# Another order of turns on five queues, with more constant products on TensorE

**Trace summary.** One profiled execution on the slowest core, in us unless ns is written; L12 is line 12 of the kernel. 1 busy time (PEld: TensorE's weight loads), 2 busy tenths in 40 slices (PEclk: granted clock), 3 DMA queues, 4 the chain that ended last, 5 costly groups with the idle time before them and its releaser, 6 DMA issues.

```text
span 3147.3 us, 59446 instructions
## 1 busy us (share of the span) xinstructions
PE 3047.3 (97%) x23003; PEld 2126.0 (68%) x23034; DVE 2202.2 (70%) x7047; ACT 1670.7 (53%) x3346; POOL 653.2 (21%) x788
## 2 busy tenths in 40 slices
PE   8999999999999999999999999999999999999999
PEld 5676676666667676666767666676666766667776
DVE  3466767767677776767777677776777777676654
ACT  1335546554665646456464655645465465545534
POOL 0011303113131221213122130312313031121312
PEclk9999999999999999999999999999999999999999
DMA  3000000000000000000000000000000000000000
GB/s 127 18 8 15 1 24 1 25 1 5 21 1 24 1 11 14 1 24 1 24 1 11 15 1 24 1 25 1 4 21 1 24 1 8 1 5 5 2 8 5
DMA packets 28761, 40.48 MB, mean 13 GB/s; under 512 B 1344, under 2 KB 17728, under 8 KB 28224
## 3 DMA queue, kind: packets, MB, share of 16 engines
q1 hardware_dynamic: 28480, 36.67, 3.6%
HBM read 28.28 MB, written 4.19 MB: 10 GB/s over the span
## 4 chain that ended last, share of the span: by engine, by line
PE 68%; DVE 16%; ACT 11%; issue 3%; POOL 2%; another core or an unknown queue 0%; DVEq 0%
PE ps L455 55%; ACT scratch L1096 8%; PE ps L933 6%; DVE scratch L1922 3%; DVE scratch L1424 3%; PE ps L1088 2%; DVE scratch L1418 2%; DVE xn L1421 2%; PE ps L462 2%; DVE stats L1436 1%; ACT L1096 1%; POOL rstd L2131 1%; PE ps L599 1%; ACT adjf L1096 1%; DVE x_in_ln L1421 1%
## 5 line engine op out<-in xcount | busy, mean ns | idle before, releaser
L1096 ACT ACTIVATE scratch<-scratch 128x512 f32<-128x512 f32 (+4 forms) x832 | 569.3, 691 | 132.7 <-DVE scratch L1922 108.2
L455 PE MATMUL ps<-scratch 128*128 128x128 f32 (+6 forms) x4608 | 533.7, 378 | 10.2 <-DVE scratch L1814 5.4
L455 PEld LDWEIGHTS ps<-weights_sb,scratch 128*128 128x128 f32 (+3 forms) x3840 | 451.9, 182 | 131.6 <-issue 104.3
L2153 POOL TENSOR_SCALAR scratch<-scratch 128x512 f32<-128x512 f32 x512 | 362.1, 723 | 759.3 <-DVE scratch L1929 758.6
L455 PE MATMUL ps<-weights_sb,scratch 128*128 128x128 f32 (+3 forms) x3840 | 492.5, 276 | 3.2 <-DVE scratch L1576 2.8
L1096 ACT ACTIVATE scratch<-ps,weights_sb 128x512 f32<-128x512 f32 x368 | 253.2, 688 | 410.0 <-PE ps L455 409.8
L455 PE MATMUL ps<-xT,weights_sb 128*128 128x512 f32 x864 | 439.6, 603 | 2.6 <-DVE scratch L1814 0.4
L455 PEld LDWEIGHTS ps<-scratch 128*128 128x128 f32 (+5 forms) x4608 | 333.9, 159 | 146.6 <-issue 71.0
L1922 DVE CUSTOM_DVE_ANT_0 scratch<-ps,nomask 128x512 f32<-128x512 f32 x512 | 333.3, 682 | 24.7 <-PE ps L455 24.7
L933 PEld LDWEIGHTS ps<-weights_sb,scratch 128*128 128x128 f32 x2048 | 226.1, 141 | 173.8 <-issue 126.5
L2131 POOL TENSOR_TENSOR rstd<-ve,minus_half 128x4 f32<-128x4 f32 x112 | 125.0, 1117 | 936.1 <-DVE ve L1421 936.1
(11 more groups left out here) (174 smaller groups left out, 4613.1 us busy)
## 6 DMA issues: line engine op xcount, KB each, us to landing
adj<-adj SPq DMA_DIRECT2D x16, 1024.0 KB, 5.4
weights_sb<-weights SPq DMA_DIRECT2D x1, 4605.0 KB, 21.7
x_in<-x SPq DMA_DIRECT2D x16, 256.0 KB, 3.1
scratch<-scratch SPq DMA_DIRECT2D x32, 128.0 KB, 2.3
out<-x SPq DMA_DIRECT2D x16, 256.0 KB, 2.3
scratch<-raw SPq DMA_DIRECT2D x1, 1645.0 KB, 11.3
weights_sb<-weights SPq DMA_DIRECT2D x1, 499.0 KB, 5.5
scratch<-raw SPq DMA_DIRECT2D x1, 384.0 KB, 4.3
```

The lines of the kernel that those rows point to most:

```text
L455: return pe.matmul(o, lhsT, rhs, start=start, stop=stop, **k)
L1096: return act.activation(o, a, func, **k)
L2153: pool.tensor_scalar(p, p, cut(g, G3_RI + n, 1), 1.0, ALU.mult, ALU.mult).then_inc(s["att_p"], 1)
```

**Old kernel.**

| what | value |
|---|---|
| time, median of 3 runs | 3150.63 us (3149.83 to 3150.64) |
| span of the profiled execution | 3147.3 us |
| VectorE busy | 2202.2 us (70%) |
| ScalarE busy | 1670.7 us (53%) |
| GpSimd busy | 653.2 us (21%) |
| chain that ended last | TensorE 68%, VectorE 16%, ScalarE 11%, issue 3%, GpSimd 2% |

**Computes.**

```python
x = x + _L0_gnn_ref(_layernorm(x), adj, ...)   # 3 GRU steps over A^T (h W)
x = x + _L0_ffn_ref(_layernorm(x), ...)        # 8 experts, top 2
x = x + _L1_gnn_ref(_layernorm(x), adj, ...)   # masked additive attention
x = x + _L1_ffn_ref(_layernorm(x), ...)        # 8 heads, 64 slices
x = x + _L2_gnn_ref(_layernorm(x), adj, ...)   # mean over neighbours
x = x + _L2_ffn_ref(_layernorm(x), ...)        # state-space block, 4 chunks of 128
x = x + _L3_gnn_ref(_layernorm(x), adj, ...)   # 2 layers of masked attention, 4 heads
x = x + _L3_ffn_ref(_layernorm(x), ...)        # 255 of 512 rows through an MLP of 512
```

**Modification.** The turns of every lane are as many as before in every string; their order differs on all five engines. The digits in TensorE's strings, each a pair of constant products, change in place and number: 187 to 302, 359 to 507, 72 to 179, 263 to 391 and 413 to 471 in the five strings. No other line changes. The diff shows SyncE's strings and, of each other engine, the third string, which is run 13 times.

```diff
@@ -76,68 +76,74 @@
 SP_TURNS = (
-    ("eala"),
+    ("aela"),
     ("el"),
-    ("lael"),
-    ("lelal"),
+    ("leal"),
+    ("lllea"),
     ("l"),
 )
 PE_TURNS = (
...
-    ("l777777lllla77llaeeee7777777aa77777laalllllllllalaeeallllelleeeleeeleeeeeeleeleelleeeaeeeeeaeelllleeleelleleee"
-     "eeleeeeeeeleealeeelalaalleeeealeealelaallaelllleaelealelelell666llellll66666lllleeaee77777leallealalllaleealel"
-     "llallelleeleeelallaellellelllleellelleaaeeelllleallleeeeleeeeeellll777777777777777777777777777777777777777lll"),
...
+    ("7la77777llll777777777lela7777777777777777777777aleleaeall77777llelllallaae1111a777777777777777777lllelleeeleee"
+     "leleeeee77eleeleeelleeaeeeeaeeelllleeelleleleeeeleee77eee7eal7777ee777leeela333333l4aaleleeealeealealallaellll"
+     "eael333333elaelleell444444llellll4444444lllleaeee77777777lea7777llelaal44444lla1leelae3lllall1elleeleeela3ll4a"
+     "el4lell44elllleellelleaaeeeellll777a77l7777eleee7leeleeeellll7777777777777777777777777777777777777777l7l7l"),
...
 ACT_TURNS = (
...
-    ("llllalallllleeellllllllaeeeeeeeeeleeeaeeleealeeelllllallallleleelllleeaeeleeeeleeelellaallllllelelallleallllle"
-     "llelellleelellellalllellaeeleealllelelllll"),
...
+    ("lllalllalllleeeeellllllalleeeeeeeealeeeeleaeleeellllalllallleleelllleeaeeleeeeeleelellalllallleleallllalellell"
+     "lleellellelelelllallellleealeeallelellllll"),
...
 DVE_TURNS = (
...
-    ("laellealleeeeellllleelaaaeaaeeallllllllllalllllelleaeleeellellleeleeeeellaellealellallelellealllleealelllleele"
-     "ellelllllllaeeleelellaealllllllllaeeeeeeeaaelllllelleelllllleelelleleellelelelaeelelellllleeelellealealeeaeell"
-     "elllalaeeeel"),
...
+    ("lealallelaeeeeaelllllaleeeaaelellllllllalellllllellaeeeaeelellelleeeealalleelleelallllelaellellalleelellllelee"
+     "ellellllllaleelelleaealellllelllalleeeeeeaaelllllelleellllleelellelleelellelelaeelelellllleeeelllealealeeaeell"
+     "elllalaeeele"),
...
 POOL_TURNS = (
...
-    ("llalelllllllellllllllllllellelllelleleellllllllle"),
...
+    ("lallelllllllellllllllllllelllelelllleeellllllllle"),
...
```

More of the change, by code:

```diff
@@ L85 @@
 PE_TURNS = (
[L86 to L95, removed]
@@ L96 @@
-    ("l777777lllla77llaeeee7777777aa77777laalllllllllalaeeallllelleeeleeeleeeeeeleeleelleeeaeeeeeaeelllleeleelleleee"
-     "eeleeeeeeeleealeeelalaalleeeealeealelaallaelllleaelealelelell666llellll66666lllleeaee77777leallealalllaleealel"
-     "llallelleeleeelallaellellelllleellelleaaeeelllleallleeeeleeeeeellll777777777777777777777777777777777777777lll"),
[L99 to L108, removed]
+    ("7777777777777777777777777777777777777777pppppp22222222222222222a111111111a1111111111aaaap1111aap1111a111111111"
+     "aa11111111111111111111111ap111a1111111111aaaa1111111111aa6666666666a666666666aa77777777777777777777777a7777777"
+     "77a7777777777aaaa7777777777aa7777777777a777777777aa77777777777777777777777a77777777777777777777777777777777777"
+     "77e7e7e7e7777777777e"),
@@ new lines @@
+    ("e777777777777777777777e77777aeee7eeeaeee77eee77eaeeeee77eaeeeeeaeaeeeeeaeee77eeeaeeeaeee7ea7777777eeeeea777777"
+     "777777777777777777777777777e7e7e7e7777aee777ea77777777777777aaaae7777777777ea7e777777777ea7eeeea77777777777777"
+     "777777aa777777777777777777777777e7e7e7e777777777e7777777ea777777777aeeaea777777777777777ea7eeeeea7777777777777"
+     "777777ea7ea7ee777ea777e77777777777e7777777777eeeeaa7777777777777777777777e7e7e7e7777aee7eeee777777777777777777"
+     "7777777777777777777777l7l7l7l777777777llllee7e7eallea777777777777777777777lalel77777l77777llalll1laal111111aa1"
+     "11111111111111111allllelleelleeeeaeeelleeleleee77eeeae7eelellleeeleeeleeleleeeeeleeeaeee7ealeeeleealaaal444lle"
+     "ee1e1111l1eele3333alall1ealllleleal33ealelellellelllla444lllleaeee7777lea7777llaela3lll111111111la1leellalelll"
+     "lealeeeeela3ll444444e4l44l4444l4lellleleellelleaaeeeellll7777al777777eleeellee7eeeellll77777777777777777777777"
+     "77777777777777777l7l7l"),
@@ new lines @@
+    ("7la77777llll777777777lela7777777777777777777777aleleaeall77777llelllallaae1111a777777777777777777lllelleeeleee"
+     "leleeeee77eleeleeelleeaeeeeaeeelllleeelleleleeeeleee77eee7eal7777ee777leeela333333l4aaleleeealeealealallaellll"
+     "eael333333elaelleell444444llellll4444444lllleaeee77777777lea7777llelaal44444lla1leelae3lllall1elleeleeela3ll4a"
+     "el4lell44elllleellelleaaeeeellll777a77l7777eleee7leeleeeellll7777777777777777777777777777777777777777l7l7l"),
+    ("7l777777777lllleeee777777ll77e7777777777777777777777777777777l77l77le77777777l77777lelleleelll2222222222222222"
+     "222222222222222222222222lleleeellllleeeee77eleeeleelleee77eee77e7777eeelleelle7lelelleee77eleeeee7el7777777eee"
+     "lee2222l33333333333333333333333l444444lleeee2222leele333333ll22l222222222222ellll222222e22222le22222l3333e3333"
+     "333lleellellellll4444444lllleeee777777777777le777777777777ll22222222222le3333ll222l222222222l2e2222le3333l44el"
+     "l22222222lllel2222eleeleell444444444444444l44lel4lelllleleellel7777e77777777777eeeellll777777777l7eleee7777lee"
+     "leeeellll7777777777777777777777777777777777777777l7l7l7l777777777lll"),
@@ new lines @@
+    ("l777777777ll7777777777777777777777777777777777777l77l77l7777777777777777l77777lllll222222222ll2222222222222222"
+     "222222222222222222222222llll7ll77l7777l7777777777777777777777777777llll777777777777777777777777777777777777777"
+     "7l7l7l7l777777777llll7777777777777777l77777777777777777777777777ll22l22llll22lllllllll111lll333333333333333333"
+     "333333l44l44l44l44444444llll4444444llll7777777777777777l77777777777777777777777777ll22l22llll22lllllllll111lll"
+     "333333333333333333333333l44l44l44l44444444llll4444444llll7777777777777777777777777777777777777777l7l7l7l777777"
+     "777ll7777777777ll7777777777llll"),
@@ L109 @@
 )
 ACT_TURNS = (
-    ("aaaaapaaaaaaaaaaeeeeeeeeea"),
-    ("eeeaeeeeeeeaeeaeaeaeeeeaeeeeeeeeeeaeaaeaeaeeeeeeeeaeeeeeaaellllllllallealllleeeelllllllleaeeeeeeleaeeeleaeeele"
-     "aelllallllllelelellleaeleleeeeeeleelelllallallleleallllalllellellllleelleelelaelllllleleeleeaalllelelllll"),
-    ("llllalallllleeellllllllaeeeeeeeeeleeeaeeleealeeelllllallallleleelllleeaeeleeeeleeelellaallllllelelallleallllle"
-     "llelellleelellellalllellaeeleealllelelllll"),
-    ("llllleeleelellleelllllllleeeeeeleeeeeleeleelllllllllleleellleleleeeeeleeelellellllllelelllllllelellellllelelee"
-     "lelllllllelleeeellleelllllllllllll"),
+    ("apaaaaaaaaaaaaaaeeeeeeeeea"),
@@ new lines @@
+    ("eeeaeeeeeeeeaeeaaeeaeeaeeeeeeeeeeeaeaaeeaeaeeeeeeeeeaeeaaeellllllllaellalllleeellllllllaeeeeeaeleeeeeeleaeelee"
+     "aellllalllllleleellleleeaeleeeeleelellealllalllealaellllellllllellllleeleelelaelllllelleeleeaallleellllll"),
+    ("lllalllalllleeeeellllllalleeeeeeeealeeeeleaeleeellllalllallleleelllleeaeeleeeeeleelellalllallleleallllalellell"
+     "lleellellelelelllallellleealeeallelellllll"),
+    ("lllleelleelllleeellllllelleeeeleeeeeeleeleelllllllllleleellleleeleeeeeleleellellllllelellllellllllelelllelelee"
+     "llelllllellleeeellelelllllllllllll"),
@@ L120 @@
 DVE_TURNS = (
[L121 to L125, removed]
-    ("laellealleeeeellllleelaaaeaaeeallllllllllalllllelleaeleeellellleeleeeeellaellealellallelellealllleealelllleele"
-     "ellelllllllaeeleelellaealllllllllaeeeeeeeaaelllllelleelllllleelelleleellelelelaeelelellllleeelellealealeeaeell"
-     "elllalaeeeel"),
-    ("leallleleeeeellllleeleeeeelllllelellellelllleleeelellleleellllllelleelllelllellelllleelelllleeelelllelllllleel"
-     "lleeelelllllllleleeeeeeellllllleellllleellleleleeeelllleleeeelelllllleelleelleleeeeellelllleeeelellellleeeeell"
+    ("aaaaaaaaaaaaaapppappaaaaapappppaappaaa"),
+    ("aeeeeeeeaeaeepeaeaeeeeeaeaeeapepeaeaeeaaeeeaeeeeaeaeeeeeaeaeeaeeeeeeaaaeeeeeeeeeeeeeeeeeeeeaeeeeeeaaeaeeeeaeaa"
+     "eaeeeeelllaleeaeaaelllllllllleallellleleealeaeleeallllelleleeelaaleelellllleleaaellealllleelellleleleelllellll"
+     "laeleeleeallealllllllelalaaleeeeeeelllllelleelllllleelleleelllllaeeleeeelleellllaleeeelllelleeeeeallelllaalaee"
+     "ele"),
+    ("lealallelaeeeeaelllllaleeeaaelellllllllalellllllellaeeeaeelellelleeeealalleelleelallllelaellellalleelellllelee"
+     "ellellllllaleelelleaealellllelllalleeeeeeaaelllllelleellllleelellelleelellelelaeelelellllleeeelllealealeeaeell"
+     "elllalaeeele"),
+    ("lellaleleeeeellllleleeeeeeelllllellllelllelllleleeeelelleellllelllleellllellellelllleelellleleleelllelllllleel"
+     "eeeelllllllllellleeeeeeellllellleellllelleleleelllleelleleleeleellllleleleelleleeeeellelllleeeelelllleleeeeell"
      "ll"),
@@ L136 @@
     ("aeaeeee"),
-    ("eeeelealllllllellllllllllllleellllllelelleelllllllle"),
-    ("llalelllllllellllllllllllellelllelleleellllllllle"),
-    ("llelllllllelllllllllllllellllelellleeelll"),
-    ("llllllellllllllllllllllllllllllllllllllllllllll"),
+    ("eeeelaellllllllellllllllllllellllellleleelelllllllle"),
+    ("lallelllllllellllllllllllelllelelllleeellllllllle"),
+    ("llellllllllellllllllllllellelllellleleell"),
```

(1 more changed line is left out.)

**After the run.** Slower: a run takes 1.7% more time than it did.

The changed kernel takes 3202.82 us (3202.2 to 3203.62) against 3150.61 us; the ratio is 1.0167 (95% interval 1.0152 to 1.0181), 52 us slower. The forecast was slower at 3190 us, from 3100 to 3245 us.

What follows compares the result with a forecast made beforehand. TensorE at full clock was taken to bound the kernel; 206 us of added products against about 164 us of room left some 40 us over 3150.6 us, so 3190 us was forecast, from 3100 to 3245 us.

Steps and rivals of the forecast that it cites:

- The bound: Whole kernel: TensorE busy 3047.3 of 3147.3 us at clock 1.00, so added constant products only fill waits or delay real products.
- The sum, surplus of products over room: Whole run: 206 us of new constant products against about 164 us of room, some 40 us too many.
- about 164 us of room: TensorE, whole run: 100 us of visible idle time plus 64 us hidden in waits over 16 graphs.
- The price of 56 ns per product: TensorE: slope between 78 products in 4.52 us and 4 in 0.39 us; 206 us in all, 12 us per graph.
- The steady state: Third string, run 13 times: 12 us of added products against about 9 us of room, 3 us slower per graph.
- The 4 us: TensorE, per graph: room hidden behind preceding products, an estimated 25 waits at about 0.16 us each; 64 us over 16 graphs.
- start and end have waits enough for their products: Start and end of the run: waits suffice for their added products; surplus beyond the steady string comes from first and last full segments.
- The order priced at nothing: Real turns in every segment: no row prices their new order; real work assumed as long as before.
- the strongest way to the other side: Each graph: new order saves 5 us of hidden gaps beyond added products' cost, giving about 3110 us; chance of faster 0.36.

Runs made afterwards that it cites:

- run 13: Not a follow-up kernel: part of "run 13 times", the number of times the third string is executed in the kernel; no time of its own.

**Why the prediction was right, and where it was off.**

**The main cause.** The change is slower because it gives TensorE 3,680 more constant products (7,996 instead of 4,316), more than its waits can hold and more than its clock needs; the order of the turns has no net share that shows beside it. Two measurements show it. With the changed order on all five queues and 3,006 of the constant products taken out, and the one long wait per graph kept full, the kernel took 3147.81 us, ratio 0.9993 (0.9983 to 1.0002) to before, instead of 3202.82 us. With the old order kept and its runs of constant products lengthened to 7,996 in all, it took 3272.25 us. Where the products stand matters as well: this is 69 us more than the change, with as many, and 4,316 of them spread in proportion over the changed order took 3166.87 us, 16 us more than before.

**The bound: right.** The prediction said that TensorE at the full clock bounds the kernel and that more constant products cannot raise the clock. After the change the clock in the steady state was 1.00 as before, and TensorE's busy share rose from 97% to 99%.

**The sum, surplus of products over room: the mechanism was right, the size 12 us short.** It set 206 us of added products (3,680 at 56 ns) against about 164 us of room and came to 40 us; 52 us were measured.

- The price of 56 ns per product holds. In the changed kernel 80 of them last 4.63 us and 10 last 0.72 us, a slope of (4.63 - 0.72) / 70 = 55.9 ns. The Trainium skill, page "TensorE: Matmul & The Clock Gate", section "Part 1: The HAM clock gate (the "warmup" mystery)", gives 55.6 ns from start to start of products of 128 columns at 2.4 GHz. The trace agrees with it.
- The steady state was forecast at 3 us per graph and gave 189.4 - 185.9 = 3.4 us. Of 12 us of added products, the idle time seen took up 3.3 us (4.6 to 1.4 us per 180 us), which leaves some 5 us for gaps hidden under the record of the product before them, where 4 us were estimated. That the hidden gaps took them is worked out as the rest, and the new order is in it too; no run took them away. The 4 us came from a guess of 25 waits per graph. The list of TensorE's waits before has 108 between 600 and 2600 us, 10 per graph, and at 0.16 us each they make 1.6 us. That this term came out near is in part luck.
- The step that failed is the sentence that start and end have waits enough for their products. Between the changed kernel and the one with 3,006 products fewer, same order, the surplus cost 8 us in the first two strings (up to GpSimd's root for the first layernorm of the fourth graph, at 407.6 against 399.4 us), 3.1 us in each of the 13 runs of the third string, 41 us together, and 8 us behind the last graph's root (521.3 against 513.0 us). The last of these 13 runs lies behind that root, so an estimated 5 of its 8 us fall to the last two strings. The steady state is where the prediction had it (3 us for each of 13 graphs, 39 us). The ends cost 13 us, where its sum had 1 to 3 us: this is most of the 12 us that it was short.

**The order priced at nothing: borne out as a sum, not part by part.** The prediction assumed that the new order leaves the real work as long as it was, since no row priced it. (It says that the order differs in every string; in the last one it differs on GpSimd only.) With the clock nearly held (0.997) and the surplus taken out, the changed kernel won 12 us against before up to the fourth graph's root, lost 8 us behind the last graph's and 4 us between. The constant products stand in other places there too, so these parts are not the order's alone. Without any constant products the changed order took 3195.48 us and the old one 3203.99 us, with 187.6 against 186.5 us per graph in the steady state. So the strongest way to the other side, an order that saves 5 us per graph of hidden gaps beyond the added products' cost, did not occur: at 2,495 pairs the changed order runs at 186.2 us per graph against 185.9. That rival's time was also worked out wrongly: it takes off 13 x 3 us and comes to 3110 us, while 5 us per graph would be 13 x 5 = 65 us and 3086 us.

**What the prediction left out: what the products are for.** It read the clock of 1.00 as nothing to gain, which holds for adding products and not for removing them. With no constant product at all the kernel before took 3203.99 us, 53 us more, at a mean clock of 0.959 against 1.00. With the changed order thinned to the old number, one wait of 3.07 us per graph was left open, TensorE stood at the lower clock level for 3.4 us behind it, and the kernel took 3166.87 us; filling that wait again brought it to 3147.81 us. So none at all, in the old order, and too many, in the changed one, cost about the same here, 53 and 52 us: the one is lost clock, the other is TensorE's time.

**What to carry to other kernels.**

In this kernel constant products were worth their place only in waits after which the granted clock would fall. Once the clock reads 1.00, each further one (56 ns here) is free only as far as idle time is left. Where they take a large share of the chain that ended last, some are too many: 11% of the span in the changed kernel, 2% before and 3% in the kernel with 4,990 that took 3147.81 us. To price such a change, count the products, multiply by the slope of two rows of different length, and set that against idle time by stretch, the ends of the kernel by themselves. To judge a new order, hold the number of fillers fixed, and look at the clock before calling what is left the order's.

**What the runs showed of the hardware that was not expected.**

In the steady state the constant products earn little more than they cost: without any, the old order took 186.5 us per graph instead of 185.9, though the clock fell to 0.97 there, since 144 products (8 us) were not done either. Nearly all of their 53 us lay in the first 440 us and behind the last graph's root, where the granted clock fell to 0.82 (60 to 236 us) and 0.92 (2950 to 3140 us).

The weight load of a constant product does not show in the rate: every one of them has its own (7,996 products in the changed kernel, and as many loads with a mean record of 99 ns), and in a row they still come every 56 ns. All load the same identity; other weights were not tried.

The same GpSimd instruction, a power of 128x4 numbers, took 1006 ns in every graph of the old order's steady state and 1390 ns in the changed order, with or without the constant products. The traces show what VectorE does beside it. In the changed kernel VectorE is in the middle of a 128x512 operation when it starts, in the kernel before VectorE starts nothing until it has ended (first the changed kernel, then before):

```profile
1164.95 0.68 DVE L1430 SCALAR_TENSOR_TENSOR x<-scratch,x 128x512 f32<-128x512 f32 x1
1165.12 1.39 POOL L2142 TENSOR_TENSOR rstd_first<-ve_first,minus_half 128x4 f32<-128x4 f32 x1 [10.99 <-DVE ve_first L1427]
```

```profile
1155.15 1.01 POOL L2136 TENSOR_TENSOR rstd_first<-ve_first,minus_half 128x4 f32<-128x4 f32 x1 [1.73 <-DVE ve_first L1421]
1156.19 1.88 DVE L1421 TENSOR_SCALAR x_in_ln<-x_in,mv_first,rstd_first 128x128 f32<-128x128 f32 x4 [1.12 <-POOL rstd_first L2136]
```

That this neighbour is the cause was not tried by a run. The kernel with 4,990 constant products has the 1390 ns too and is level with the kernel before, so they cost nothing that shows.
